# Splitting the attention's first weights and context inside the query stage, and storing query tiles from ScalarE's queue

**Profile.** One profiled execution on the slowest core, in us unless ns is written; L12 is line 12 of the kernel. 1 busy time (PEld: TensorE's weight loads), 2 busy tenths in 40 slices (PEclk: granted clock), 3 DMA queues, 4 the chain that ended last, 5 costly groups with the idle time before them and its releaser, 6 DMA issues. The chain is left out here.

```text
span 2744.7 us, 47437 instructions
## 1 busy us (share of the span) xinstructions
PE 2546.6 (93%) x16986; PEld 2397.5 (87%) x16986; DVE 1707.1 (62%) x2801; ACT 1341.6 (49%) x2357; POOL 430.5 (16%) x730
## 2 busy tenths in 40 slices
PE   5899999979999999999999999999999697999279
PEld 4688889979999999999999999999999675989167
DVE  9777775246666666666766666766666375258832
ACT  5421112335555555555655555655555345368732
POOL 2110100001111111111111111111111173001000
PEclk9999999989999999999999999999999798999689
DMA  6612233442222332222232222232221061012411
GB/s 194 192 58 93 79 95 119 136 145 73 81 78 68 84 108 75 75 76 83 79 95 81 77 73 75 80 81 78 69 79 51 28 195 55 27 66 87 168 39 54
DMA packets 177683, 243.63 MB, mean 89 GB/s; under 512 B 11659, under 2 KB 143755, under 8 KB 177540
## 3 DMA queue, kind: packets, MB, share of 16 engines
q1 hardware_dynamic: 176260, 234.41, 28.8%
q10 hardware_dynamic: 1280, 7.35, 0.7%
HBM read 195.57 MB, written 46.14 MB: 88 GB/s over the span
## 5 line engine op out<-in xcount | busy, mean ns | idle before, releaser
L134 PE MATMUL psum<-p_wh,p_ch 128*125 128x256 f32 x1536 | 442.7, 288 | 0.9 <-DVE p_kt L1279 0.9
L135 PE MATMUL psum<-p_wl,p_ch 128*125 128x256 f32 x1536 | 431.7, 281 | 0.0
L136 PE MATMUL psum<-p_wh,p_cl 128*125 128x256 f32 x1536 | 431.6, 281 | 0.0
L134 PE MATMUL psum<-p_ch,p_wh 128*128 128x374 f32 (+1 forms) x1024 | 344.5, 336 | 16.8 <-DVE p_cl L1270 16.8
L1226 ACT ACTIVATE p_p<-psum,p_negm 112x751 f32<-112x751 f32 x256 | 225.2, 885 | 258.0 <-DVE p_negm L1298 258.0
L136 PE MATMUL psum<-p_ch,p_wl 128*128 128x374 f32 (+1 forms) x1024 | 344.1, 336 | 0.0
L135 PE MATMUL psum<-p_cl,p_wh 128*128 128x374 f32 (+1 forms) x1024 | 342.9, 335 | 0.0
L1279 DVE TENSOR_TENSOR p_kt<-psum,p_kt 64x376 fp32r<-64x376 f32 (+1 forms) x256 | 140.2, 548 | 265.2 <-ACT p_kt L1209 263.4
L134 PEld LDWEIGHTS psum<-p_wh,p_ch 128*125 128x125 f32 x1536 | 285.4, 186 | 1.1 <-DVE p_kt L1279 1.1
L135 PEld LDWEIGHTS psum<-p_wl,p_ch 128*125 128x125 f32 x1536 | 285.9, 186 | 0.0
L136 PEld LDWEIGHTS psum<-p_wh,p_cl 128*125 128x125 f32 x1536 | 285.2, 186 | 0.0
(11 more groups left out here) (265 smaller groups left out, 6068.2 us busy)
## 6 DMA issues: line engine op xcount, KB each, us to landing
kv_land<-in_ctx_t SPq DMA_DIRECT2D x256, 376.0 KB, 3.3
p_q<-scratch_qT SPq DMA_DIRECT2D x64, 224.0 KB, 3.7
p_sq<-in_w_q SPq DMA_DIRECT2D x24, 384.0 KB, 3.6
scratch_wdq<-p_st SPq DMA_DIRECT2D x24, 384.0 KB, 2.6
kv_wland<-in_wkv SPq DMA_DIRECT2D x8, 1024.0 KB, 8.7
p_ctxn<-in_ctx SPq DMA_DIRECT2D x8, 896.0 KB, 9.2
kv_x<-scratch_x SPq DMA_DIRECT2D x14, 512.0 KB, 4.0
scratch_qT<-p_stage SPq DMA_DIRECT2D x56, 128.0 KB, 1.7
```

What stands on the lines that cost most here:

```text
L134: nc.tensor.matmul(out, a_hi, b_hi, start=first, stop=False)
L135: nc.tensor.matmul(out, a_hi, b_lo, start=False, stop=False)
L136: return nc.tensor.matmul(out, a_lo, b_hi, start=False, stop=last)
```

**Timings so far.**

| what | value |
|---|---|
| profiled execution, device time | 2746.45 us |
| its span in the profile | 2744.7 us |
| TensorE busy (page, part 1) | 2546.6 us, 93% |
| VectorE, ScalarE busy | 1707.1 us, 1341.6 us |
| store of a query tile, 128 KB, issue to landing (part 6) | 1.7 us median, 11.1 us longest |
| issue of such a store by SyncE | 0.333 us median |
| copy of a query tile by ScalarE (56 of them) | 0.385 us median |
| one from the next in the query stage, TensorE bound | 1.44 us |
| load of weights, of a context piece, issue to landing (part 6) | 8.7 us, 3.3 us median |
| granted clock of TensorE, 540 to 557, 557 to 567, 567 to 582 us | 0.91, 0.50, 0.87 |

**Computes.**

```python
def _L1_xattn_ref(x, context, Wq, Wkv, null_kv, Wout, ln_scale, ln_bias):
    # x (8, 224, 512), context (8, 750, 1024), 16 heads of 64
    q = _split_heads(jnp.einsum('bnd,df->bnf', x, Wq))
    kv = jnp.einsum('bmc,cf->bmf', context, Wkv)
    k, v = jnp.split(kv, 2, axis=-1)
    k, v = (_split_heads(k), _split_heads(v))
    ...                                   # a null key and value go in front
    q = q * scale
    sim = jnp.einsum('bhid,bhjd->bhij', q, k)
    attn = jax.nn.softmax(sim, axis=-1)
    out = jnp.einsum('bhij,bhjd->bhid', attn, v)
    ...
    return out

x = x + jnp.tanh(g_xattn[0]) * _L0_xattn_ref(_layernorm(x, axis=-1), ...)
x = x + jnp.tanh(g_ffn[0]) * _L0_ffn_ref(_layernorm(x, axis=-1), ...)
x = x + jnp.tanh(g_xattn[1]) * _L1_xattn_ref(_layernorm(x, axis=-1), ctx_2048, ...)
x = x + jnp.tanh(g_ffn[1]) * _L1_ffn_ref(_layernorm(x, axis=-1), ...)
```

**Modification.** ScalarE issues the store of each query tile behind its own copy. In the last chunk ScalarE splits the key weights after group 2 and a context piece after each of groups 3 to 6, and VectorE subtracts the low halves. The split tiles have addresses that lie over the feed-forward's second weights (`w2h`, `w2l`), which are read no more in the query projection; the attention's other tiles are laid out around them. In the attention the five splits and VectorE's starting credit on `c_lo` are gone. SyncE no longer stands behind the stores when it comes to `kv.first`. A few pure renamings of `ch` and `cl` are left out here.

```diff
--- before.py
+++ after.py
@@ -737,11 +737,6 @@
                     if k == 2 * CN - 1:
                         sp.wait_ge(tr_ready, 2 * CT * CN)
                         kv.first(sp)
-                    for g in range(NG):
-                        e = (k - CN) * NG + g
-                        sp.wait_ge(q_done, e + 1)
-                        sp.dma_start(d["qT"][P * g:P * (g + 1), CW * (k - CN):CW * (k - CN + 1)], stage[:, e % RG, :]
-                                     ).then_inc(q_kept[e % RG], 16)
                 for i in range(RG):
                     sp.wait_ge(q_kept[i], 16 * CN * NG // RG)
                 sp.wait_ge(q_stored, 16 * NQ)
@@ -801,8 +796,17 @@
                         if e >= RG:
                             act.wait_ge(q_kept[e % RG], 16 * (e // RG))
                         a(stage[:, e % RG, :], psum[:, BANKS[e % RG], 0:CW], ACT.Copy, scale=DH ** -0.5).then_inc(q_done, 1)
+                        act.wait_ge(q_done, e + 1)
+                        act.dma_start(d["qT"][P * g:P * (g + 1), CW * (k - CN):CW * (k - CN + 1)], stage[:, e % RG, :]
+                                      ).then_inc(q_kept[e % RG], 16)
                         if g in (4, 5) and k + 1 < 2 * CN:
                             hi(k + 1, g - 4)
+                        if g == 2 and k + 1 == 2 * CN:
+                            act.wait_ge(kv.w_in[0], 16)
+                            a(kv.wh[:, 0], kv.weights[:, 0], ACT.Copy).then_inc(kv.w_hi, 1)
+                        if 3 <= g <= 6 and k + 1 == 2 * CN:
+                            act.wait_ge(kv.c_in[g - 3], 16)
+                            a(kv.piece(kv.ch, g - 3), kv.context[:, g - 3], ACT.Copy).then_inc(kv.c_hi, 1)
 
             @block.vector
             def _(dve):
@@ -921,6 +925,13 @@
                             normalise(k + 1, n)
                         for n in range(CT):
                             lo(k + 1, n)
+                dve.sem_inc(kv.c_lo, 4)
+                dve.wait_ge(kv.w_hi, 1)
+                v.tensor_tensor(kv.wl[:, 0], kv.weights[:, 0], f(kv.wh[:, 0]), ALU.subtract).then_inc(kv.w_lo, 1)
+                for j in range(4):
+                    dve.wait_ge(kv.c_hi, j + 1)
+                    v.tensor_tensor(kv.piece(kv.cl, j), kv.context[:, j], f(kv.piece(kv.ch, j)), ALU.subtract
+                                    ).then_inc(kv.c_lo, 1)
 
             @block.tensor
             def _(pe):
@@ -993,12 +1004,22 @@
     GW = 4 * DH
     HW = 376
     LO = M - HW
+    UNDER = 2 * KD * FF0
+    HOME = 4 * KC * GW + 2 * KC * HW
 
     def __init__(self, m, d):
         self.d = d
         self.weights = m.sb("wland", [P, 2, KC, self.GW])
         self.context = m.sb("land", [P, 4, 2, self.HW])
         self.w_in, self.c_in = [m.sem("wk_in"), m.sem("wv_in")], [m.sem(f"c_in{i}") for i in range(4)]
+        _, self.wh, self.wl, self.ch, self.cl = m.passing(
+            ("under", [P, self.UNDER], F32), ("wh", [P, 2, KC, self.GW], F32R), ("wl", [P, 2, KC, self.GW], F32R),
+            ("ch", [P, KC, self.HW], F32R), ("cl", [P, KC, self.HW], F32R))
+        self.w_hi, self.w_lo, self.c_hi, self.c_lo = m.sem("w_hi"), m.sem("w_lo"), m.sem("c_hi"), m.sem("c_lo")
+
+    def piece(self, tile, j):
+
+        return tile[:, 2 * j:2 * j + 2, :]
 
     def load_weights(self, sp, g, i):
 
@@ -1045,15 +1066,17 @@
     NU = NG * B
     with Mem(nc, "p4") as m:
         wland, land, w_in, c_in = kv.weights, kv.context, kv.w_in, kv.c_in
-        wh, wl = m.sb("wh", [P, 2, KC, GW], F32R), m.sb("wl", [P, 2, KC, GW], F32R)
-        ch, cl = m.sb("ch", [P, 2, KC, HW], F32R), m.sb("cl", [P, 2, KC, HW], F32R)
         kt_ = m.sb("kt", [P, 2, HG, MP], F32R)
         v_ = m.sb("v", [P, 2, 6, HG, 2 * DH], F32R)
+        ph, pl = m.sb("ph", [P, 4, 2 * S], F32R), m.sb("pl", [P, 4, 2 * S], F32R)
+        tmp = m.sb("tmp", [DH, 2, S])
+        m.sb("rest", [P, kv.UNDER - (2 * HG * MP + 2 * 6 * HG * 2 * DH + 2 * 4 * 2 * S + 2 * S)])
+        m.sb("home", [P, kv.HOME])
+        wh, wl = kv.wh, kv.wl
+        ch, cl = [kv.ch, m.sb("ch1", [P, KC, HW], F32R)], [kv.cl, m.sb("cl1", [P, KC, HW], F32R)]
         q32 = m.sb("q32", [P, HG, S])
         qh, ql = m.sb("qh", [P, 2, HG, S], F32R), m.sb("ql", [P, 2, HG, S], F32R)
         p = m.sb("p", [TT, 4, MP])
-        ph, pl = m.sb("ph", [P, 4, 2 * S], F32R), m.sb("pl", [P, 4, 2 * S], F32R)
-        tmp = m.sb("tmp", [DH, 2, S])
         ao = m.sb("ao", [P, 2, 2, S])
         negm, rsum, rinv = m.sb("negm", [TT, 4]), m.sb("rsum", [TT, 4]), m.sb("rinv", [TT, 4])
         hold = m.sb("hold", [TT, 4])
@@ -1061,8 +1084,8 @@
         nv, nvr = m.sb("nv", [1, DH]), m.sb("nvr", [1, HG, 2 * DH], F32R)
 
         s = m.sem
-        w_hi, w_lo = s("w_hi"), s("w_lo")
-        c_hi, c_lo = s("c_hi"), s("c_lo")
+        w_hi, w_lo = kv.w_hi, kv.w_lo
+        c_hi, c_lo = kv.c_hi, kv.c_lo
         q_in, q_hi, q_lo = s("q_in"), s("q_hi"), s("q_lo")
         null_in, null_own, null_row = s("null_in"), s("null_own"), s("null_row")
         sc_ready, mx_done, exp_done = s("sc_ready"), s("mx_done"), s("exp_done")
@@ -1195,8 +1218,7 @@
                         w, j = u + (1 if step[0] == "C" else 2), int(step[1])
                         act.wait_ge(c_in[j % 4], w * 32 + (j // 4) * 16 + 16)
                         rows_free(act, u, j)
-                        nc.scalar.activation(ch[:, j // 4, 2 * (j % 4):2 * (j % 4) + 2, :], land[:, j % 4], ACT.Copy
-                                             ).then_inc(c_hi, 1)
+                        nc.scalar.activation(kv.piece(ch[j // 4], j % 4), land[:, j % 4], ACT.Copy).then_inc(c_hi, 1)
 
                 def project(u, par, i):
 
@@ -1239,8 +1261,6 @@
                             nc.scalar.activation(tmp[:, h % 2, :], psum[DH:P, 5, 0:S], ACT.Copy).then_inc(at_hi, 1)
 
                 act.sem_inc(exp_done, 2)
-                for step in ("K", "c0", "c1", "c2", "c3"):
-                    split(step, -2, 1, 0)
                 for step in ("V", "C4", "C5", "C6", "C7"):
                     split(step, -1, 1, 0)
                 for i in range(NP):
@@ -1266,8 +1286,8 @@
                     else:
                         w, j = u + (1 if step[0] == "C" else 2), int(step[1])
                         dve.wait_ge(c_hi, w * 8 + j + 1)
-                        at = (slice(None), j // 4, slice(2 * (j % 4), 2 * (j % 4) + 2))
-                        v.tensor_tensor(cl[at], land[:, j % 4], f(ch[at]), ALU.subtract).then_inc(c_lo, 1)
+                        v.tensor_tensor(kv.piece(cl[j // 4], j % 4), land[:, j % 4], f(kv.piece(ch[j // 4], j % 4)),
+                                        ALU.subtract).then_inc(c_lo, 1)
 
                 def project(u, par, i):
                     kind, half, j = group(i)
@@ -1317,13 +1337,10 @@
                             v.tensor_tensor(ao[DH * (h % 2):DH * (h % 2 + 1), par, h // 2, :], psum[0:DH, 5, 0:S],
                                             tmp[:, h % 2, :], ALU.add).then_inc(at_done, 1)
 
-                dve.sem_inc(c_lo, 4)
                 dve.sem_inc(at_done, 2)
                 dve.sem_inc(pj_lo, 2)
                 for i in range(4):
                     dve.sem_inc(ao_out[i], 16)
-                for step in ("K", "c0", "c1", "c2", "c3"):
-                    split(step, -2, 1, 0)
 
                 null = Chain(dve, null_own)
                 null.n = 1
...
```

More of the change, by code:

```diff
@@ L1368, in project @@
                             ins = three(nc, psum[:, 6 + i % 2, 0:c1 - c0], wh[:, 0, kt, cols], wl[:, 0, kt, cols],
-                                        ch[:, half, kt, c0:c1], cl[:, half, kt, c0:c1], first, last)
+                                        ch[half][:, kt, c0:c1], cl[half][:, kt, c0:c1], first, last)
                         else:
@@ L1372, in project @@
                             ins = three(nc, psum[0:ROWS, 6 + i % 2, 0:GW],
-                                        ch[:, half, kt, c0:c0 + ROWS], cl[:, half, kt, c0:c0 + ROWS],
+                                        ch[half][:, kt, c0:c0 + ROWS], cl[half][:, kt, c0:c0 + ROWS],
                                         wh[:, 1, kt, :], wl[:, 1, kt, :], first, last)
```

**Predicted.** TensorE was taken to bound both stages, standing still 16.8 us at their border. Savings of 7.7 (splits), 2 (earlier border) and 0.4 (clock), about 10 us off 2748.7, gave 2738.5 us, range 2734 to 2744.

**Effect.** Change in run time: -0.31%.

The changed kernel took 2740.75 us in the median of 7 runs (2733.1 to 2741.4); the kernel before, in the same rounds, 2747.42 us (2743.58 to 2751.5). The ratio is 0.9969, with a 95% interval of 0.9958 to 0.998: faster by 0.31%, some 8.5 us by the ratio and 6.7 us by the medians. The profiled execution took 2741.4 us, with a span of 2739.6 us.

What follows compares the result with a forecast made beforehand.

Steps and rivals of the forecast that it cites:

- The five splits into high and low halves leave TensorE's path: Opening of the attention: TensorE's first projection can start at the barrier instead of idling through the splits, saving 7.7 us.
- The store's wait leaves, and the border moves: End of the query stage: ScalarE's 9.4 us wait shrinks, moving the border from 559.2 to about 557, 2 us.
- ScalarE's last chunk: End of the query stage: ScalarE's copies, issues, weights and pieces take some 13 us from 540.2, to 553.5 to 554.
- the four copies behind the old wait: Query stage's end: ScalarE's last four copies start at 554.35 us because of the store's wait, instead of some 547.
- The danger named for the slower side: Last chunks: stores still stand behind loads (11.1 us) or issues hold ScalarE some 4 us each; about 2757 us; slower: 0.04.
- Some clock comes back: After the border gap: half clock cost some 1.8 us; a quarter of that is counted as gain, 0.4 us.
- TensorE's second need should come in time: Attention's opening: value weights and four more pieces are ready in time, as two projections take some 8 to 10 us.
- All later work shifts with it: After the border: all later work moves earlier by the gain, about 10 us, as TensorE is busy nearly throughout.

Runs made afterwards that it cites:

- second trace: The changed kernel run once more, nothing altered, for another trace and more times, against the kernel before: 2738.17 us, ratio 0.9977.

**Why the prediction held, and where a step of it failed.**

The main cause is TensorE's standstill between the query stage and the attention: 16.8 us before, 5.5 us in the changed kernel. It is 5.4 us again in a second trace, and 11.2 with the stores moved alone. 1.5 and 3.3 us of that, in the two traces, were given back at once, behind a wait that the change created. What was left from the first copy of a query tile to VectorE's first maximum over the attention's scores, 9.9 and 8.2 us less than before, is what the whole kernel shows within its scatter: 8.5 us by the ratio in the first rounds, 6.3 in the second. The forecast was 2738.5 us, about 10 us less; measured were 2740.75 and, in the second rounds, 2738.17 us.

That the number came so near is in part luck. The forecast added 7.7 us for the splits taken off TensorE's path, 2 us for an earlier barrier between the stages and 0.4 us of clock. The first trace shows 7.6 us, 3.8 us and nothing, and takes off 1.5 us for which the forecast had no term: 9.9 us. The second shows 7.6, 3.8 and minus 3.3: 8.2 us. A term that was too small and a loss that was left out made up for each other. The forecast also counted from 2748.7 us, and the kernel before took 2747.4 us in the rounds of the comparison.

- **The five splits into high and low halves leave TensorE's path, forecast at 7.7 us.** They did: TensorE's first matmul came 0.1 us behind the barrier, where it had come 7.7 us behind it. They were not free in their new place, as ScalarE's last copy stood 1.9 us later after the first one than with the stores moved alone (it ended at 86.6 against 84.7 us). So the two parts together shortened the standstill by 5.7 us more than the stores alone.
- **The store's wait leaves, and the border moves, forecast at 2 us.** Larger than forecast. The query stage, from the first copy to the end of the last, went from 90.0 to 86.6 us, and the barrier stood 3.07 us behind the last copy instead of 3.50: 3.8 us. The term was small because ScalarE's last chunk was put at 13 us and took 11.4 (540.06 to 551.5 us). Its own terms, eight copies at 0.9 us, 1.91 and 3.3 us, add up to 12.4 us, and they too were high: an issue took 0.34 us, and copy and issue together 0.75 us, not 0.9. The forecast also put the four copies behind the old wait at some 547 us without it; at 1.44 us each behind the one at 544.52 they would have begun at 545.96.
- **The stores get through beside the loads.** The danger named for the slower side was that they stand behind 3.5 MB as one had (11.1 us to landing), or that issues hold ScalarE up. The longest landing was 6.2 us, ScalarE waited 2.7 us in all for three of them, and no issue took over 0.41 us; neither came. The Trainium skill says, in "DMA: Bandwidth & Descriptors", section "Queues, rings and completion order", that SyncE and ScalarE each own one row of rings on the same 16 DMA engines, and that an engine takes turns between rows packet by packet; by that rule a store on ScalarE's row does not stand behind SyncE's loads but shares the engines with them, and the trace agrees: 6.2 us to landing at most beside the loads, not 11.1. Its section "Issuing engines are not separate DMA queues" says that issuing from several engines saves only the sequencer's issue time. Here it saved more: with this move alone the longest wait for a store fell from 9.4 to 2.4 us and the kernel gained 3.3 us. Part of that may be that the loads start earlier as well; the two were not run apart.
- **Some clock comes back, forecast at 0.4 us, a quarter of 1.8.** Not there. In the first 10 us from TensorE's first attention matmul on, the granted clock was 0.80 before (from 567.0 us) and 0.80 after (from 554.66 us), with 13 weight loads at half clock in each, though TensorE had stood still for a third of the time only. In the second trace it was 0.85, with 10 of them, but 15 more ran at half clock behind the wait for the bank.
- **The step that failed: TensorE's second need should come in time.** The forecast looked at whether the value weights and four more pieces would be split when TensorE wanted them, and put nothing else at the opening of the attention. They did come before their users wanted them. But ScalarE and VectorE split them in program order ahead of copying the first two key groups out of PSUM. Before, TensorE was so late that these splits were over when its first group was done: the last one ended at 572.8 us, and ScalarE took up the group at 573.2. Now TensorE was early, its third group had to wait for the first one's bank, and the time from first matmul to first score maximum rose from 37.6 to 39.1 and 40.9 us. What shows it is the order alone: in the changed kernel with the two groups copied ahead of the pieces it is 37.6 us again. With the splits moved and the stores left on SyncE's queue, the time fell from 43.4 to 38.4 us by the same order, and the kernel gained 4.9 us on the kernel before where it had gained nothing (ratios 0.9982 and 0.9997, whose intervals overlap a little). Each of these traces is one execution. The page "PSUM — Partial Sum Buffer" of the Trainium skill states, in "Engine vs sequencer instructions", that "ScalarE/VectorE/GpSimdE queues are strict FIFO"; the trace agrees: with the splits moved, the stores on SyncE's queue and the old order, TensorE had finished its first group by some 565 us, and ScalarE's copy of it starts at 570.49 us, 0.1 us before the end of the last piece split.
- **All later work shifts with it.** On average, yes; in a single trace, no. The lead on the kernel before was 10.8 us at the first maximum and 5.1 us at the end in one trace, 6.2 and 9.5 in the other; of these, 0.9 us in the one and minus 2.1 us in the other were there before the query stage began. With the changed kernel's addresses alone no difference showed (ratio 1.0004, interval 0.9996 to 1.0013, so at most 3.6 us slower), and as the lead grew in the second trace, nothing in the layout takes it back each time. The same kernel scatters by 8 us (2733.1 to 2741.4), and where in each execution that comes from is left open.

**What to carry to other kernels.**

When work is moved ahead of a stage so that the next stage starts earlier, read what the engines do in the first microseconds of that stage: an order that was hidden while TensorE was late becomes a wait once it is on time. Put the work that frees a buffer ahead of work that waits for a load. And a small store that gates a buffer should not be queued behind megabytes of loads; the wait for it shows as an engine idle at the end of the stage, not as DMA time.

**What the runs showed of the hardware.**

- The stores cost ScalarE 0.34 us each to issue (338 to 412 ns over 56), about what SyncE took (0.33 us), and they landed after 1.7 us in the median from either queue.
- The parts do not add up: 5.4 us at the border from the stores and 0.3 from the splits, but 9.9 and 8.2 from both. Alone, the splits made the barrier 1.5 us later (95.0 against 93.5 us behind the first copy of a query tile), and then ScalarE waited 7.0 us for piece loads, against 4.2 and 4.4 us with the stores moved too. The four loads landed after 5.1 us in the median, and again after 5.1 us in the kernel that copies the groups first with the stores on SyncE's queue; in the two traces of the changed kernel it was 4.0 and 4.2 us. Why they were slower in those two kernels stays open.
- In the second trace of the changed kernel the granted clock was 0.83 between 568 and 578 us, behind a wait of 1.9 us; in the first one, behind a wait of 1.2 us, it was 1.00 between 565 and 575 us. With the groups copied first and no such wait it was 1.00 from 563 to 573 us. So part of what the new wait cost came as clock, in one execution and not in the other: in the second trace 15 weight loads behind the wait took 0.33 us each and followed each other at 0.21 instead of 0.12 us, by these rows an estimate of 1.4 us. With 0.7 us more of waiting and 0.4 us less of half clock at the start, that is the 1.8 us by which the two traces differ from first matmul to first score maximum (40.9 and 39.1).
